# Shift column of chunk 1 on GpSimd, another order of the head's modulation columns, 48 warm-up transposes

## The edit

`WARM_UP` goes from 44 to 48. GpSimd, ahead of the weights of q and k, multiplies the four 128 x 128 blocks of chunk 1's shift weights with silu(c) in one operation and adds the four blocks up in two more, in the tile `part`. TensorE makes chunk 2's shift column first, then chunk 1's shift column from `part`, and then goes on as before; block 0's low-part product of q now stands behind chunk 3's scale column. VectorE makes chunk 3's part and reads chunk 2's column inside it, ahead of block 0's low part.

```diff
--- before.py
+++ after.py
@@ -36,13 +36,14 @@
 RSQRT_SEED = float(0x5F1FFFF9)
 RSQRT_A, RSQRT_B = 0.703952253, 2.38924456
 HALLEY = 0.375 * RSQRT_A
-WARM_UP = 44
+WARM_UP = 48
 SPREAD = 96
 HI, LO = 0, 1
 SHIFT, SCALE1 = 0, 1
 
 
 DVE_COLS = (1, 2, 3)
+POOL_COL = 1
 
 ROW_GA, ROW_SB, ROW_CB, ROW_GB = range(4)
 GATE_A, GATE_B = 0, 1
@@ -160,7 +161,7 @@
         d_spare = [sem(f"d_spare{i}") for i in range(SPARE)]
         d_out = [sem(f"d_out{n}") for n in range(len(PIECES))]
         s_const, s_ones, s_cs = sem("s_const"), sem("s_ones"), sem("s_cs")
-        s_colpart, s_cols, s_mod1 = sem("s_colpart"), sem("s_cols"), sem("s_mod1")
+        s_colpart, s_colpool, s_cols, s_mod1 = sem("s_colpart"), sem("s_colpool"), sem("s_cols"), sem("s_mod1")
         s_part, s_parthi, s_partlo, s_row, s_guard, s_rowdone = (sem("s_part"), sem("s_parthi"), sem("s_partlo"),
                                                                  sem("s_row"), sem("s_guard"), sem("s_rowdone"))
         s_chain, s_xn, s_shift, s_xn_act = sem("s_chain"), sem("s_xn"), sem("s_shift"), sem("s_xn_act")
@@ -401,6 +402,15 @@
                     pool.tensor_tensor(hT_hl[:, LO, k, cols], hF[:, k, cols], as_f32(hT_hl[:, HI, k, cols]),
                                        ALU.subtract).then_inc(s_hlo_pool, 1)
 
+
+            pool.wait_ge(d_cols[POOL_COL], 16)
+            pool.wait_ge(s_cs, 1)
+            pool.wait_ge(s_xn, 1)
+            pool.tensor_tensor(part.rearrange("p (j m) -> p j m", j=KT), cols_in[:, POOL_COL, :, SHIFT, :],
+                               cS[:, :].unsqueeze(2).broadcast_to([P, KT, P]), ALU.mult).then_inc(s_colpool, 1)
+            for n, half in enumerate((2 * P, P)):
+                pool.wait_ge(s_colpool, n + 1)
+                pool.tensor_tensor(part[:, 0:half], part[:, 0:half], part[:, half:2 * half], ALU.add).then_inc(s_colpool, 1)
 
             for a in range(2):
                 pool.wait_ge(d_w0[a], 16)
@@ -853,12 +863,10 @@
             mod1_cols(0)
             col_part(1)
             col_part(2, lambda: mod1_cols(1))
+            col_part(3, lambda: mod1_cols(2))
             h_lo_first(0)
-            mod1_cols(2)
-            col_part(3)
-            h_lo_first(1)
             mod1_cols(3)
-            for k in range(2, KT):
+            for k in range(1, KT):
                 h_lo_first(k)
             row_part(ROW_GA, range(KT - 1))
             q_lo(0)
@@ -1121,7 +1129,10 @@
                 column = ps[bank_cols(k)][:, a * SPREAD:(a + 1) * SPREAD]
                 if k >= 2 and a == SHIFT:
                     pe.wait_ge(s_mod1, k - 1)
-                if k in DVE_COLS and a == SCALE1:
+                if (k, a) == (POOL_COL, SHIFT):
+                    pe.wait_ge(s_colpool, 3)
+                    ins = pe.matmul(column, part[:, 0:P], ones[:, :].broadcast_to([P, SPREAD]), start=True, stop=True)
+                elif k in DVE_COLS and a == SCALE1:
                     pe.wait_ge(s_colpart, KT * (DVE_COLS.index(k) + 1))
                     ins = pe.matmul(column, cols_part[k], ones[:, :].broadcast_to([P, SPREAD]), start=True, stop=True)
                 else:
@@ -1227,15 +1238,16 @@
                     ins = pe.transpose(ps[k][:, t * P:(t + 1) * P], xn[:, t, k * P:(k + 1) * P], ident[:, :])
                     if t == ST - 1:
                         ins.then_inc(s_xT, 1)
+            modulation_col(2, SHIFT)
             modulation_col(1, SHIFT)
             modulation_col(1, SCALE1)
-            modulation_col(2, SHIFT)
             modulation_col(2, SCALE1)
             modulation_col(3, SHIFT)
             pe.wait_ge(s_wqklo, 1)
-            project_first_q([0], [0], True, False)
+            project_first_q([0], [], True, False)
             project_first_q([1], [], False, False)
             modulation_col(3, SCALE1)
+            project_first_q([], [0], False, False)
 
             first_k = (lambda p: w_hl[:, 0, p, D:D + DH]), (lambda p: hT_hl[:, p, 0, :])
             pe.wait_ge(s_w0hi, 2)
```

## The program it belongs to

```python
mod = (silu(c) @ wmod).reshape(6, 512)
sa, ca, ga, sb, cb, gb = mod                     # sa: shift, ca: scale of the first norm
h = layernorm(x) * (1 + ca) + sa
x = x + guard(ga) * attention(h, w_qkv, w_o)     # 16 heads of 128
h = layernorm(x) * (1 + cb) + sb
x = x + guard(gb) * ffn(h)                       # 1408 hidden, integer weights
```

## Baseline

| | before |
|---|---|
| median of 3 executions | 314.64 us (313.35 to 314.83) |
| the profiled execution's own time | 314.12 us |
| its span (slowest core, core 4) | 312.3 us |
| spans of cores 0 to 7 | 311.0, 311.0, 310.6, 310.6, 312.3, 311.0, 312.1, 310.5 us |
| granted TensorE clock of cores 0 to 7 | 1.000, 1.000, 0.997, 0.996, 0.994, 0.997, 0.994, 0.996 |
| TensorE matmuls busy | 303.3 us (97%) |
| VectorE, ScalarE, GpSimd busy | 223.6, 184.7, 129.0 us |
| granted clock of core 4, 12 to 14 us | 0.50 |

### Profiler output for the unedited kernel

The page is one execution under the profiler, slowest core; times in us unless marked ns, Lnnn a source line. Parts: engine busy times, 40 slices in busy tenths (PEclk is TensorE's granted clock), DMA queues, the critical chain, the costliest instruction groups (busy, mean ns, idle before and its releaser), DMA issues.

```text
span 312.3 us, 4235 instructions; the slowest of 8 cores (310.5 to 312.3 us)
## 1 busy us (share of the span) xinstructions
PE 303.3 (97%) x1450; PEld 255.3 (82%) x1450; DVE 223.6 (72%) x393; ACT 184.7 (59%) x351; POOL 129.0 (41%) x113
## 2 busy tenths in 40 slices
PE   7799999999999999999999999999999999999993
PEld 7788888888888888888878888888887999888882
DVE  2778897878888867968888867759777857333334
ACT  3168578668768585866486785855881446353210
POOL 1143844899564546546365645543510210000002
PEclk9799999999999999999999999999999999999999
DMA  6992982177552952466152451300410009500003
GB/s 178 305 318 50 284 211 91 56 227 147 183 184 71 306 174 84 147 225 201 36 194 76 165 167 38 134 1 2 146 56 0 2 6 286 215 0 3 0 2 136
DMA packets 12695, 39.90 MB, mean 128 GB/s; under 512 B 1792, under 2 KB 2048, under 8 KB 12160
## 3 DMA queue, kind: packets, MB, share of 16 engines
q1 hardware_dynamic: 12240, 39.21, 40.6%
q10 hardware_dynamic: 432, 0.40, 0.4%
HBM read 38.55 MB, written 1.05 MB: 127 GB/s over the span
## 4 chain that ended last, share of the span: by engine, by line
PE 94%; DMA 2%; issue 1%; DVE 1%; SPq 1%; POOL 0%; POOLq 0%
PE bank L1000 87%; DMA w_int<-wmod_cols 2%; PE bank L1016 2%; PE bank L1130 1%; PE bank L1078 1%; PE bank L1227 1%; PE bank L1139 1%; SPq L297 1%; PE bank L1110 1%; POOL res L435 0%; PE bank L1106 0%; PE bank L1081 0%; PE bank L1126 0%; POOLq L77 0%; DVE hF L980 0%
## 5 line engine op out<-in xcount | busy, mean ns | idle before, releaser
L1000 PE MATMUL bank<-hT_hl,w_hl 128*128 128x512 f32 (+1 forms) x676 | 153.4, 382 | 0.0
L1000 PEld LDWEIGHTS bank<-hT_hl,w_hl 128*128 128x128 f32 x676 | 123.3, 188 | 24.9 <-issue 0.6
L369 POOL TENSOR_TENSOR w_hl<-wqkv_raw,w_hl 128x512 fp32r<-128x512 f32 x48 | 61.8, 1301 | 33.9 <-ACT w_hl L456 29.6
L1000 PE MATMUL bank<-wo_hl,v_hl 128*128 128x512 f32 x208 | 50.0, 390 | 0.0
L487 ACT ACTIVATE bank<-bank,neg_max 128x512 f32<-128x512 f32 x62 | 40.7, 657 | 11.4 <-DVE neg_max L700 11.4
L1000 PE MATMUL bank<-k_hl,q_hl 128*128 128x512 f32 x192 | 46.1, 389 | 0.0
L1000 PEld LDWEIGHTS bank<-wo_hl,v_hl 128*128 128x128 f32 x208 | 38.9, 188 | 8.0
L700 DVE TENSOR_REDUCE neg_max<-bank 128x1 f32<-128x512 f32 x64 | 41.7, 686 | 0.8 <-PE bank L1000 0.6
L1000 PEld LDWEIGHTS bank<-k_hl,q_hl 128*128 128x128 f32 x192 | 36.0, 188 | 7.5
L390 POOL TENSOR_TENSOR wo_hl<-wo_raw,wo_hl 128x512 fp32r<-128x512 f32 x16 | 20.6, 1298 | 30.1 <-ACT wo_hl L470 30.1
L395 POOL TENSOR_TENSOR v_hl<-v_sum,v_hl 128x512 fp32r<-128x512 f32 x15 | 19.5, 1297 | 25.2 <-ACT v_hl L517 25.1
(11 more groups left out here) (136 smaller groups left out, 387.2 us busy)
## 6 DMA issues: line engine op xcount, KB each, us to landing
w_int<-wffn SPq DMA_DIRECT2D x15, 768.0 KB, 6.4
wqkv_raw<-wqkv SPq DMA_DIRECT2D x15, 512.0 KB, 5.8
wqkv_raw<-wqkv SPq DMA_DIRECT2D x18, 256.0 KB, 3.9
wo_raw<-wo SPq DMA_DIRECT2D x16, 256.0 KB, 3.6
hF<-wmod_rows SPq DMA_DIRECT2D x3, 1024.0 KB, 7.7
wqkv_raw<-wffn SPq DMA_DIRECT2D x3, 768.0 KB, 5.5
w_int<-wmod_cols SPq DMA_DIRECT2D x4, 512.0 KB, 9.3
res<-x SPq DMA_DIRECT2D x4, 256.0 KB, 4.5
```

Of the source, the lines that this page charges most:

```text
L369: return pool.tensor_tensor(w_hl[:, h % 2, LO, cols], wqkv_raw[:, h % 2, a, :, :].rearrange("p k n -> p (k n)"), as_f32(w_hl[:, h % 2, HI, ...
L1000: ins = pe.matmul(out_, lhsT_hl(left), rhs_hl(right), start=start and n == 0, stop=stop and n == len(passes) - 1)
```

## On the chip

The kernel needs nearly the same time, 0.4% more.

| | before | after |
|---|---|---|
| median | 314.1 us (17 executions) | 315.28 us (17 executions) |
| ratio to before | | 1.004, 95% interval 1.0026 to 1.0054 |
| the profiled execution's own time | 314.12 us | 315.36 us |
| its span (slowest core) | 312.3 us (core 4) | 313.6 us (core 0) |
| spans of cores 0 to 7 | see above | 313.6, 311.2, 311.9, 312.3, 312.0, 311.0, 312.2, 312.2 us |

The change made the kernel 0.4% slower; the forecast was 0.2% faster.

The account below looks back on a forecast made before the run. TensorE, busy 97% of the span, was taken as the bound. On the slowest core, -1.3 us from the warm-ups and +0.7 us in the head gave -0.6 us: 314.0 us, range 312.9 to 315.5.

Parts of the forecast that it names:

- The warm-up: Before chunk 0's weights: four more transposes fill 0.58 us of TensorE's 1.73 us gap; if the clock holds, 1.3 us gained.
- The head's loss: First 24 us, every core: later columns, GpSimd waits and the moved low part together cost 0.7 us.
- Chunk 1's column complete 0.25 us later: TensorE's shift columns: chunk 2's eight matmuls go ahead, so chunk 1's column completes about 0.25 us later than 16.42 us.
- TensorE's saved time falling into the wait for VectorE: At chunk 2's parts, behind chunk 1's column read: TensorE already waits there, so its freed time falls into this wait.
- Low part of block 0 moved: VectorE's low part of block 0 goes behind chunk 3's column, costing another 0.1 to 0.3 us.
- GpSimd's cost as 0.5 us of waiting where weights land late: Chunk 1's shift column: GpSimd needs 2.3 us; where weights land late, TensorE waits some 0.5 us for it.
- The way to the other side: Longer waits for GpSimd and VectorE's chunk 2 parts lower the clock again, 1.3 us, 0.7 us kept: 316.6 us; slower 0.12.

## Looking back

### Why the prediction was wrong

**What made it slower.** The head of the kernel became longer on every core: the median span of a core whose clock held went from 310.5 to 311.9 us, and TensorE, busy 97% of the time, gives nothing of it back later. With one part at a time added, GpSimd's column cost 0.5 us, the new order of the columns 0.4 us and the moved low parts 0.4 us; the four more warm-ups at most 0.1 us. On top of that TensorE's clock fell to 1.2 GHz on 28 of 128 cores (eight cores in 16 executions, counted by a mean granted clock of 0.994 or less), most of them behind a wait for VectorE that the change had stretched from 0.4 to 1.29 us: with this wait filled with idle transposes it was 3 of 96. The slowest core, in the median, took 312.40 us before, 311.45 us with the 48 warm-ups alone, 312.45 us with the whole change and the wait filled, and 313.40 us with the whole change; the time went from 314.1 to 315.28 us.

**Two steps failed.** The forecast was a sum: 1.3 us gained on the slowest core by the warm-ups, since its clock would hold, and 0.7 us lost in the head on every core, together 0.6 us faster. The head lost 1.3 to 1.4 us, not 0.7 us. And the gain of 1.3 us was booked in full: alone it was 0.2 to 0.9 us, and a second fall of the clock, which the sum put at nothing, took about 1 us.

**The warm-up: mechanism right, its size and its place in the sum wrong.** The prediction read that the slowest core was slow because its clock had been 0.50 during the transposes, behind a gap of 1.73 us, and that four more warm-ups would prevent it. With the 48 warm-ups alone fewer cores fell, 5 of 96 where 29 of 224 had. The median went from 314.23 to 313.29 us, but the mean only from 314.04 to 313.84 us, as an execution with a fallen core was 0.5 us longer than such a one before; why, no run shows, and the interval of the ratio holds 1. In the changed kernel the gain was lost again, because the clock has a second place to fall. With that place filled with idle transposes the kernel took 314.3 us.

On the core that fell there, 0.50 was granted about 0.8 us after TensorE went on behind the wait of 1.29 us. The Trainium skill, page "TensorE: Matmul & The Clock Gate", section "HAM oscillation — how this bites in real kernels", describes waits between bursts of matmuls, of about 3 to 5 us there, that send the clock back to the lower level. The trace agrees in kind, but not in size: here 1.29 us was enough on one core of eight, and the measurement decides.

**The head's loss: the term that was mis-sized.** The prediction took 0.7 us; 1.3 to 1.4 us was measured in the spans. Its pieces:

- Chunk 1's column complete 0.25 us later, and TensorE's saved time falling into the wait for VectorE: right. The later read (0.22 us later, counted from the end of the transposes) and the saved 0.65 us make the wait 0.9 us longer. With chunk 1's columns first again, cores whose clock held won 0.4 us, and the wait was 0.40 instead of 1.29 us.
- Low part of block 0 moved, "another 0.1 to 0.3 us": it was 0.4 us. The price is not block 0's own low part but chunk 1's behind it. VectorE had made that one ahead of chunk 3's copy; after the change it makes it behind that copy, and the weight load of the product that needs it waits 0.47 us. With the low parts back where they were, ScalarE first read q 9.06 instead of 9.46 us after the end of the transposes.
- GpSimd's cost as 0.5 us of waiting where weights land late: this came true on one core of the profile, which read q 9.94 us after the transposes where six others took 9.46 us, but it was not the only form. Where they land early, GpSimd's multiplication runs beside VectorE's normalisations, which take 1.72 instead of 1.00 us, and the 16 transposes, which wait for the tiles, took 2.13 to 2.80 us instead of 1.91 to 2.08 us. The prediction priced GpSimd's operations and left VectorE's as they were. With GpSimd held back until the normalisations were done they took 1.00 us again, and TensorE waited up to 0.59 us for GpSimd instead; nothing was won, and the kernel took 316.9 us. The Trainium skill, page "SBUF — State Buffer", section "Who interferes with whom", says that GpSimd and VectorE share a pair of SBUF ports, and that of two instructions that need it the one issued first holds it for its whole length. The trace agrees that they hinder each other: the normalisation that started 0.27 us after GpSimd's multiplication took 1.27 us, where the one ahead of it had taken 0.54 us, and ended 0.29 us behind the multiplication.

**The way to the other side.** It was named: the longer wait lets the clock fall once more. Its price, 316.6 us, kept nothing of the warm-up's gain and added a fall. With the gain kept the same terms give 314.0 + 1.3 = 315.3 us, and that 315.28 us was measured, with a fallen core in 15 of 16 executions, is luck: the sum started at 314.64 us, the median of three executions, where 17 give 314.1 us; its gain was too large and its loss in the head too small. The measured 0.4% lies within the 0.5% that the prediction gave a chance of 0.73; what it had wrong is the direction. The trace of the kernel before pointed to it: TensorE already waited 0.4 us for VectorE, all that the change saved on TensorE lay before that wait, and the clock of two cores had fallen behind gaps of 1.73 and 1.77 us, not far above 0.4 + 0.9 = 1.3 us.

Not settled: how large the gain of the warm-ups alone is, why a fallen core costs more with them, and whether GpSimd's column could pay with its chain shorter; no run tried that.

### What to carry to other kernels

- Before taking work off an engine, look at what ends its next wait. Here TensorE was spared 0.65 us (a shift column in 0.22 instead of 0.87 us) ahead of a wait for VectorE, and the wait grew by 0.9 us, since the reordering had moved VectorE's release later as well.
- Work for an idle engine has a price at its neighbour: list what runs beside it in those microseconds, and allow for both getting slower.
- With one core in seven at the lower clock, the slowest of eight is mostly such a core: 37 of 50 executions before the change had one. Count where the clock can fall, all such places and not only the one in the profile, and look at the spans of cores whose clock held apart from the slowest.

### What the runs showed of the hardware

- The clock fell behind short gaps, and not each time: behind 1.73 and 1.77 us on two cores before the change, behind 1.99 and 1.80 us in two other profiles; behind the one wait of 1.29 us on one core of eight; behind waits of 0.59 and 1.29 us with 0.7 us of work between on three of the five cores with 0.55 us or more of the first; behind waits of 1.00 or 1.15 us and then 0.40 us on two of four cores. A core with a gap of 1.25 us ahead of chunk 0's columns and another with 1.47 us kept it.
- At 0.50 it stayed for about 3.4 us with TensorE busy again (11.5 to 14.9 us on core 4 before, 17.8 to 21.2 us on core 0 after), and for about 6.8 us on three cores of the kernel in which GpSimd waited for the normalisations and on one core of the kernel with chunk 1's columns first.
- Two normalisations on VectorE of 128x512 float32: 1.00 us alone, 1.72 us beside GpSimd's multiplication; that one 1.04 us alone, up to 1.25 us beside them. Where the multiplication started while the last normalisation was under way (two cores of the kernel with the wait filled), it took 1.37 us, and the normalisations kept their 1.00 us. GpSimd's two additions in SBUF, of 256 and of 128 columns, took 1.25 to 1.32 us together, more than the multiplication of 512 columns.
